# Attention and experts kernel: products, splits and loads placed anew, and a last product by halves

**Profiler page.** One profiled execution on the slowest core, in us unless ns is written; L12 is line 12 of the kernel. 1 busy time (PEld: TensorE's weight loads), 2 busy tenths in 40 slices (PEclk: granted clock), 3 DMA queues, 4 the chain that ended last, 5 costly groups with the idle time before them and its releaser, 6 DMA issues.

```text
span 161.2 us, 3399 instructions; the slowest of 8 cores (158.3 to 161.3 us)
## 1 busy us (share of the span) xinstructions
PE 147.8 (92%) x1220; PEld 127.5 (79%) x1220; DVE 106.9 (66%) x324; ACT 93.9 (58%) x186; POOL 73.2 (45%) x91
## 2 busy tenths in 40 slices
PE   6969969889699999999999999999999999899991
PEld 5758758867467788768878775889999999899990
DVE  4477459999659936998698756315766872962452
ACT  7544433568466978646697667695534617536330
POOL 8688924599938975606000001036333432733500
PEclk9999999999879999999999999999999999999999
DMA  3996969961570635751410000000000001000001
GB/s 95 197 265 173 282 142 321 303 211 27 166 209 17 193 126 194 260 156 51 165 37 0 2 6 2 0 0 4 0 0 4 2 0 65 0 4 0 0 0 65
DMA packets 15323, 15.08 MB, mean 94 GB/s; under 512 B 1771, under 2 KB 14411, under 8 KB 15307
## 3 DMA queue, kind: packets, MB, share of 16 engines
q1 hardware_dynamic: 14795, 14.03, 30.2%
q10 hardware_dynamic: 512, 0.85, 1.6%
HBM read 7.98 MB, written 0.52 MB: 53 GB/s over the span
## 4 chain that ended last, share of the span: by engine, by line
PE 69%; DVE 10%; DMA 9%; ACT 4%; SPq 2%; issue 2%; ACTq 1%; DVEq 0%
PE g_bank L884 20%; PE s_bank L884 11%; PE o_bank L1082 10%; PE t_bank L1061 9%; PE s_bank L1048 8%; PE g_bank L892 5%; DMA prob<-in_watt 4%; DMA stack_k<-w_down 3%; DMA stack_q<-wexp_stack 2%; DVE mx L708 2%; SPq L365 2%; PE g_bank L1003 2%; PE g_bank L1009 1%; ACT prob L548 1%; DVE first L824 1%
## 5 line engine op out<-in xcount | busy, mean ns | idle before, releaser
L548 ACT ACTIVATE prob<-t_bank 128x384 f32<-128x384 f32 (+1 forms) x64 | 32.6, 543 | 10.5 <-PE t_bank L1061 6.6
L1048 PE MATMUL s_bank<-stack_k,stack_q 128*128 128x256 f32 x128 | 29.1, 312 | 2.8 <-DMA stack_k<-w_down 1.4
L1061 PE MATMUL t_bank<-stack_q,stack_k 128*128 128x256 f32 x128 | 26.1, 294 | 1.6 <-DMA stack_q<-wexp_stack 1.5
L1048 PEld LDWEIGHTS s_bank<-stack_k,stack_q 128*128 128x128 f32 x128 | 19.6, 189 | 8.7 <-DVE mx L708 2.2
L1061 PEld LDWEIGHTS t_bank<-stack_q,stack_k 128*128 128x128 f32 x128 | 19.4, 191 | 3.9 <-DMA stack_q<-wexp_stack 1.7
L708 DVE TENSOR_REDUCE mx<-s_bank 128x2 f32<-128x512 f32 x32 | 20.7, 685 | 2.7 <-PE s_bank L1048 2.5
L522 POOL TENSOR_TENSOR staging_q<-raw_own,staging_q 128x512 fp32r<-128x512 f32 x10 | 12.9, 1292 | 19.3 <-ACT staging_q L624 19.1
L1082 PE MATMUL o_bank<-prob,val 128*32 128x256 f32 (+1 forms) x256 | 16.5, 383 | 0.0
L884 PE MATMUL g_bank<-act_t,w_up 128*128 128x256 f32 x120 | 16.2, 284 | 0.0
L517 POOL TENSOR_SCALAR_AFFINE_SELECT prob<-prob 128x256 f32<-128x256 f32 x32 | 13.4, 439 | 5.1 <-ACT prob L548 5.0
L884 PEld LDWEIGHTS g_bank<-act_t,w_up 128*128 128x128 f32 x120 | 15.1, 191 | 0.4 <-issue 0.4
(11 more groups left out here) (151 smaller groups left out, 286.5 us busy)
## 6 DMA issues: line engine op xcount, KB each, us to landing
stack_k<-w_down SPq DMA_DIRECT2D x24, 128.0 KB, 2.7
sums<-in_w SPq DMA_DIRECT2D x4, 512.0 KB, 4.3
raw_own<-in_w SPq DMA_DIRECT2D x4, 512.0 KB, 4.4
prob<-in_watt SPq DMA_DIRECT2D x3, 512.0 KB, 6.6
stack_q<-staging_q SPq DMA_DIRECT2D x12, 128.0 KB, 2.1
stack_q<-staging_q ACTq DMA_DIRECT2D x3, 256.0 KB, 4.4
stack_q<-staging_q SPq DMA_DIRECT2D x3, 256.0 KB, 3.5
x_in<-in_x SPq DMA_DIRECT2D x2, 256.0 KB, 4.4
```

What stands on the lines that cost most here:

```text
L548: nc.scalar.activation(prob[:, h % HALF, low:], t_bank[n % 2][:, low:], ACT.Exp, scale=HD ** -0.5) \
L1048: return nc.tensor.matmul(s_bank[g % 2][:, c * S:(c + 1) * S], stack_q[q][:, at(h), c * P:(c + 1) * P], stack_k[q][:, at(h), h % 2, :], st ...
L1061: return nc.tensor.matmul(t_bank[n % 2][:, col:col + S], stack_k[u % B][:, at(h), h % 2, c * P:(c + 1) * P], stack_q[u % B][:, at(h), :], ...
```

**Starting point.**

| what | value |
|---|---|
| time, median of 3 runs | 163.44 us (163.4 to 164.45) |
| the profiled execution's own time | 164.04 us |
| its span on the slowest core | 161.2 us |
| TensorE products (PE), busy | 147.8 us, 92% |
| weight loads of TensorE (PEld), busy | 127.5 us, 79% |
| VectorE (DVE), ScalarE (ACT), GpSimd (POOL), busy | 106.9, 93.9, 73.2 us |

**Task.**

```python
x = x + xattn(layernorm(x), ctx, ctx)
x = x + experts(layernorm(x))
# xattn: h = mha1(x, x, x), causal; then mha2(h, ctx, ctx), not causal
#   mha: q, k, v = x W + b; softmax(q k / sqrt(HD)) v; out W_o + b_o   (H = 16, HD = 16, D = 256, S = 256)
# experts: scores = x W_gate + b_gate; the two best of 8 experts, weighted by their scores
#   y_e = relu(x W1_e + b1_e) W2_e + b2_e;  out = sum over e of w_e y_e
```

**Modification.** Start ticks, jobs, value groups, splits and loads move to other ticks; nine of 22 weight splits instead of twelve are finished on GpSimd; the products that keep TensorE warm after a tick go from 12 to 19; load 3 (the first expert's pair, up and down) goes from tick 5 to tick -2 and loads 4 and 5 follow other splits. The last expert product writes its second half into another bank of PSUM, and its first half is added, and stored, by itself.

```diff
-S_START = (0, 9, 17, 25, 43, 53, 63, 71)
-T_START = (13, 22, 30, 41, 58, 66, 75, 84)
+S_START = (0, 9, 17, 25, 43, 54, 63, 71)
+T_START = (14, 22, 30, 41, 58, 66, 75, 84)
-WARM_AFTER = {-19: 6, 3: 1, 4: 1, 5: 1, 6: 1, 7: 1, 8: 1}
+WARM_AFTER = {-19: 6, -5: 1, -2: 1, 6: 4, 7: 1, 14: 1, 17: 1, 19: 2, 20: 1, 21: 1}
 JOBS_AT = {
-    -19: [("xt", 0)], -5: [("k1", 0)], -4: [("k1", 1)],
-    -3: [("q1", 0), ("q1", 1), ("xt", 1), ("foldb", 0), ("fold", 0)], -1: [("k1", 2), ("k1", 3)],
-    1: [("v1", 0)], 3: [("q1", 2)], 4: [("q1", 3)], 6: [("v1", 1)],
-    9: [("mt", 0)], 10: [("k2", 0)], 11: [("k2", 1)], 17: [("mt", 1)], 25: [("mt", 2)], 27: [("hd", 0)],
+    -19: [("xt", 0)], -6: [("k1", 0)], -4: [("k1", 1)], -3: [("q1", 0), ("q1", 1), ("foldb", 0), ("xt", 1)],
+    -2: [("fold", 0)], -1: [("k1", 2), ("k1", 3)], 1: [("v1", 0)], 2: [("q1", 2)], 3: [("q1", 3)], 5: [("v1", 1)],
+    9: [("mt", 0)], 11: [("k2", 0), ("k2", 1)], 17: [("mt", 1)], 25: [("mt", 2)], 27: [("hd", 0)], 29: [("ot", 0)],
...
-POOL_SPLITS = {3, 5, 6, 7, 8, 9, 10, 13, 15, 17, 18, 19}
+POOL_SPLITS = {2, 3, 5, 6, 7, 9, 11, 18, 19}
 SPLITS_AT = {
-    -3: [2], 2: [3], 8: [4, 5], 13: [6], 14: [7], 15: [8], 18: [9], 20: [10], 21: [11], 27: [12], 29: [13], 32: [14],
-    34: [15], 38: [16, 17], 54: [18], 56: [19], 59: [20], 67: [21],
+    -19: [2], -1: [3], 8: [4, 5], 9: [6, 7], 15: [8, 9], 20: [10], 21: [11], 27: [12], 29: [13], 32: [14], 36: [15],
+    37: [16], 43: [17], 48: [18], 58: [19], 60: [20], 66: [21],
 }
-LOADS_AT = {5: [3], 12: [4], 17: [5], 21: [6], 25: [7], 35: [8], 38: [9], 54: [10]}
+LOADS_AT = {-2: [3], 4: [4], 14: [5], 23: [6], 31: [7], 32: [8], 39: [9], 43: [10]}
-LN1_STATS, LN1_NORM = -5, -3
-CTX_SPLIT = (3, 7)
-CTX_LOAD, GATE_SPLIT, B2_REST = -2, 10, 13
-FOLDED_BIAS = 15
+LN1_STATS, LN1_NORM = -6, -2
+CTX_SPLIT = (2, 3)
+CTX_LOAD, GATE_SPLIT, B2_REST = -2, 10, 10
+FOLDED_BIAS = 10
...
 VALUES_AT = {
-    23: [0, 1], 29: [2], 30: [3], 35: [4], 42: [5], 48: [6], 52: [7], 62: [8], 68: [9], 73: [10], 74: [11],
-    83: [12], 85: [13], 88: [14], 92: [15],
+    23: [0, 1], 30: [2, 3], 35: [4], 42: [5], 48: [6], 52: [7], 64: [8], 68: [9], 74: [10, 11], 83: [12], 85: [13],
+    88: [14], 92: [15],
 }
...
             def store(q):
+                if q == B - 1:
+                    sp.wait_ge(first_added, 1)
+                    for t in range(2):
+                        if t == 1:
+                            sp.wait_ge(y_added, (E + 1) * B)
+                        sp.dma_start(out[q, t * P:(t + 1) * P, :], acc[q][:, t, :]).then_inc(out_stored, DMA_INC)
+                    return
...
                         for t in range(2):
+                            if t == 1 and number == B * E - 1:
+                                ins.then_inc(first_added, 1)
+                                dve.wait_ge(done[name], B * E)
+                                g = t_bank[0][:, :].rearrange("p (c s) -> p c s", c=2)
...
+                            to = t_bank[0] if o == 1 and half_done is not None else g
+                            last = nc.tensor.matmul(to[:, o * D:(o + 1) * D], still[:, a, c, o * P:(o + 1) * P],
...
+                    if o == 0 and half_done is not None:
+                        last.then_inc(half_done, 1)
```

More of the change, by code:

```diff
@@ L115 @@
 EARLY_SPLITS = 2
-POOL_SPLITS = {3, 5, 6, 7, 8, 9, 10, 13, 15, 17, 18, 19}
+POOL_SPLITS = {2, 3, 5, 6, 7, 9, 11, 18, 19}
 LOWS_LATER = 1
 SPLITS_AT = {
-    -3: [2], 2: [3], 8: [4, 5], 13: [6], 14: [7], 15: [8], 18: [9], 20: [10], 21: [11], 27: [12], 29: [13], 32: [14],
-    34: [15], 38: [16, 17], 54: [18], 56: [19], 59: [20], 67: [21],
-}
-LOADS_AT = {5: [3], 12: [4], 17: [5], 21: [6], 25: [7], 35: [8], 38: [9], 54: [10]}
-LN1_STATS, LN1_NORM = -5, -3
-CTX_SPLIT = (3, 7)
-CTX_LOAD, GATE_SPLIT, B2_REST = -2, 10, 13
-FOLDED_BIAS = 15
-KEYS_FILL = (35, 56)
-RESIDUAL = (25, 30)
-LN2_VAR, LN2_NORM = (84, 96), (85, 97)
+    -19: [2], -1: [3], 8: [4, 5], 9: [6, 7], 15: [8, 9], 20: [10], 21: [11], 27: [12], 29: [13], 32: [14], 36: [15],
+    37: [16], 43: [17], 48: [18], 58: [19], 60: [20], 66: [21],
+}
+LOADS_AT = {-2: [3], 4: [4], 14: [5], 23: [6], 31: [7], 32: [8], 39: [9], 43: [10]}
[3 more added lines that the diff above has]
+FOLDED_BIAS = 10
+KEYS_FILL = (32, 48)
+RESIDUAL = (22, 31)
+LN2_VAR, LN2_NORM = (82, 95), (83, 97)
 LATE = {
[3 rows of a table removed]
+    ("bw", 0), ("bw", 1), ("foldb", 0), ("hd", 2), ("hd", 6), ("k1", 0), ("k1", 3), ("k2", 0), ("k2", 1), ("mt", 3),
+    ("ot", 2), ("ot", 4), ("ot", 6), ("q1", 1), ("q1", 2), ("q2", 3), ("v1", 0), ("v1", 1), ("v2", 0), ("w2", 9),
+    ("w2", 13), ("wo", 0), ("xt", 1),
 }
@@ L272, in build @@
             sem(n) for n in ("ln1", "ln2", "ctx_high", "ctx_split", "res_ready", "y_added", "gate_step"))
+        first_half, first_added = sem("first_half"), sem("first_added")
         relu_done, hid_hi, hid_lo = (sem(n) for n in ("relu_done", "hid_hi", "hid_lo"))
@@ L434, in _ @@
                 store(q)
-            sp.wait_ge(out_stored, DMA_INC * B)
+            sp.wait_ge(out_stored, DMA_INC * (B + 1))
         @block.gpsimd
@@ L733, in evacuate @@
                     dve.wait_ge(high[name], number + 1)
+                elif (name, number) == ("w2", B * E - 1):
+                    dve.wait_ge(first_half, 1)
                 else:
@@ L877, in _, with product @@
             pe.wait_ge(ident_in, DMA_INC)
-            def product(g, weights, data, weights_stay):
+            def product(g, weights, data, weights_stay, half_done=None):
                 still, moving = (weights, data) if weights_stay else (data, weights)
@@ L883, in product @@
                         for a, b in ((HI, HI), (HI, LO), (LO, HI)):
-                            last = nc.tensor.matmul(g[:, o * D:(o + 1) * D], still[:, a, c, o * P:(o + 1) * P],
+                            to = t_bank[0] if o == 1 and half_done is not None else g
+                            last = nc.tensor.matmul(to[:, o * D:(o + 1) * D], still[:, a, c, o * P:(o + 1) * P],
                                                     moving[:, b, c, :], start=(c == 0 and a == b),
                                                     stop=(c == C2 - 1 and a == LO))
+                    if o == 0 and half_done is not None:
+                        last.then_inc(half_done, 1)
                 return last
@@ L997, in job @@
                     pe.wait_ge(hid_lo, number + 1)
-                    last = product(g, w_down[:, number % E], hid[number % HIDDEN], False)
+                    if number == B * E - 1:
+                        pe.wait_ge(exp_done, H * UNITS)
+                    last = product(g, w_down[:, number % E], hid[number % HIDDEN], False,
+                                   first_half if number == B * E - 1 else None)
                 elif name == "hd":
```

**Effect.** Run time went down by 1.3%.

The changed kernel takes 161.56 us (median of 4 runs, 161.39 to 162.17); four runs of the kernel before on the same chip have a median of 163.94 us. The ratio is 0.9866, 95% interval [0.9826, 0.9907]: 1.3% or 2.2 us faster.

The account below looks back on a forecast made before the run. TensorE was taken to bound the kernel from about 45 us on, after a ramp of waits. Terms 1.2 + 1.0 + 0.4 + 0.2 - 0.5 gave 2.3 us saved: 161.1 us predicted, between 159.2 and 163.6 us.

Parts of the forecast that it names:

- ScalarE waits for the second expert's load, and so the maxima are sent late; with the load there sooner they leave earlier: Ramp: third in_w load, issued at 32.74 us, holds ScalarE, so unit 0's second-half maxima go only at 38.60 us.
- 1.2 us from the wait at 40 to 45 us: Ramp: TensorE idles 1.83 us for the row maxima between 40 and 45 us; 1.2 us taken back.
- 0.4 us from 35 to 40 us: Ramp: TensorE idles about 0.74 us between 35 and 40 us; 0.4 us taken back.
- 1.0 us from the clock: Between 40 and 45 us the granted clock averages 0.75; 1.0 us of the lost clock taken back.
- 0.5 us charged for warming products: Seven extra warming products, 1.6 us of TensorE time, mostly in idle slots; 0.5 us charged.
- 0.2 us from the halves: At the end: by halves the last add ends about 0.2 us earlier; two stores have nearly one's landing time.
- The joined value groups: Three joined value groups move work that TensorE does anyway; gain or cost nothing.
- The way to slower that the prediction named: Early loads queue before unit 0's stacks and maxima, scores start some 2 us later: about 165.5 us; slower by over 1%: 0.10.

Follow-up runs that it names:

- longer VectorE stream: The kernel before with 16 one-column fills on VectorE at the start, where it waits for x anyway, and nothing else; ratio to before 0.9975.

**Why the prediction was right, and where its steps failed.**

The forecast was 161.1 us, faster, and 161.56 us was measured. The direction held; that the number came so close is in good part luck. Of the 2.3 us forecast, 2.1 us were to come from the ramp (the stretch to about 45 us, in which TensorE waits for transfers and splits), and most of the 2.2 us measured came from elsewhere.

The main cause is two small parts behind the ramp. From the first expert product to the end of the span the cores took 57.9 us before (58.4 and 58.7 us on two of them), 57.4 us with only the last product done by halves, and 56.6 us with, besides, the transposed gate product of the second sequence one place earlier; the changed kernel takes 56.6 to 57.0 us. All cores share these 1.3 us. The kernel with these two parts and the old order everywhere else took 0.9 us less than the kernel before (ratio 0.9945, interval [0.9904, 0.9986]). Next come 0.7 us outside the recorded span. All that lies ahead of the first expert product, the ramp included, became only 0.3 us shorter in the mean of the cores (101.9 to 101.6 us).

In the ramp the largest part that was tried is the early load of the first expert with its splits. Added to the kernel with the halves and the earlier gate product, it took the ratio to the kernel before from 0.9945 to 0.9809, 2.2 us of about 164, more than the whole new order keeps; its entries (load 3, two splits, load 5) were tried together. It sends a later load of 512 KB (load 5) out some 2 us or more ahead of the 8 KB of row maxima that TensorE needs. Before, with the load 0.02 us ahead of them on one core, the maxima took 3.90 us. In ten traces of ten kernels, eight cores each, TensorE waited 0.7 to 2.3 us for the maxima on all 34 cores where a load went out between 0.4 us ahead of them and 0.06 us behind, and on none of the 46 where the loads stood 1.8 us or more ahead and 0.2 us or more behind. Putting loads beside the maxima again, in the changed kernel, brought the wait back on all cores and cost 4 us in all.

What the meeting cost was not the wait but the clock. This is the time from the first shifted scores to the first expert product, in four kernels with the old order there (before, halves alone, halves with the earlier gate product, longer VectorE stream):

| cores | wait for the maxima, us | granted clock | to the first expert product, us |
|---|---|---|---|
| 6 | none | full throughout | 68.0 to 68.6 |
| 15 | 0.9 to 1.5 | full throughout | 67.9 to 68.1 |
| 11 | 1.1 to 2.2 | fell to 0.5 (1.2 GHz) | 69.0 to 70.5 |

A wait of up to 1.5 us at the full clock cost nothing that shows. On the cores where the clock fell after it, four of eight in the kernel before, the products that followed ran slower, and 1 us or more was lost. The two value groups took 2.3 us or more on each of those four, and 1.44 us on every core once the load was out of the way. The time is that of the slowest core, so what hits some cores counts in full: the early load took 0.9 us from the mean span and 1.9 us from the longest, each to some 0.3 us.

Step by step:

- "ScalarE waits for the second expert's load, and so the maxima are sent late; with the load there sooner they leave earlier": failed. In the kernel before ScalarE stood idle for that load 0.25 us at most, 0.13 us on core 1, from which the forecast was made. In the changed kernel the maxima leave 1.0 us later (39.08 against 38.08 us), and they land in time because no large load starts with them.
- 1.2 us from the wait at 40 to 45 us and 0.4 us from 35 to 40 us: the wait for the maxima went, but the stretch up to the first value group is only 0.13 us shorter. The first shifted scores start 1.4 us later than before (34.69 against 33.27 us), which uses up what was gained. These two terms were wrong by 1.5 us, and the first of them priced a wait that had cost nothing by itself.
- 1.0 us from the clock: 0.56 us in the value groups in the mean of the cores, 0.8 us up to the first transposed heads. A lowered clock is not the only way to long value groups: with halves alone, three cores took 2.3 us for them at the full clock, waiting for GpSimd.
- 0.5 us charged for warming products: with the six late ones taken out the ratio was 0.984 against 0.987. They cost nothing that shows and do not hold the clock either.
- 0.2 us from the halves: 0.6 us in the mean, 0.5 us on six of the eight cores. The add ends 0.14 us sooner after the last product; the rest lies between that add and the end of the span, where the last store now carries half as much. The sum had taken the landing as unchanged.
- The joined value groups (two pairs are new, not three) were taken as free, and nothing in the runs speaks against it. What grew is a wait for the heads of unit 1, from 0.3 to 0.9 us on the mean of the cores in every trace with the new order. There no groups were joined; the job that transposes these heads stands one tick ahead of the product that needs them, and stood two ticks ahead before. That this is the reason was read from the trace and not tried alone.
- Missed: the gate product of the second sequence one place earlier takes away a wait of 0.7 us, and this swap alone gave 0.9 us of mean span.
- Missed: 0.7 us lie outside the recorded span. Four warming products added to the kernel before brought the time outside from 2.5 to 1.7 us.

Together, in mean spans: halves and gate 1.2 us (159.86 to 158.62 us), the early load 0.9 us more (to 157.68 us), and 0.7 us given back by the rest of the new placement (to 158.41 us), each good to some 0.3 us, with 0.7 to 0.9 us won outside the span. The parts that were tried, without the rest, have a ratio of 0.9809 against 0.9866 of the whole; the intervals overlap a little, so it is not shown that the rest cost time in all, but neither that it gained any. Part of what it gave back is the later start of the shifted scores: with the early load alone they start at 33.70 us, as without it (33.58 us). Which entry of the tables makes them late was not tried.

The way to slower that the prediction named, loads in front of unit 0's small transfers, is real: the run with loads beside the maxima measured it (4 us above the changed kernel), and the kernel before had a milder form. The change moved the loads out of that place.

The two transfers met although different engines had issued them. The Trainium skill, "Trainium Kernel Development and Optimization", Key Constraints, says that transfers from SyncE, ScalarE and GpSimd run on the same 16 DMA engines and interleave. The trace agrees: the 8 KB from ScalarE's queue took 3.90 us beside a load from SyncE's.

**What to carry to other kernels.**

A small transfer on the critical path should be placed against the large loads by the moment at which both are issued, and not beside one: here a load 1.8 us or more ahead of it or 0.2 us behind it did no harm, one from 0.4 us ahead to 0.06 us behind made TensorE wait. Before pricing a wait, compare cores that have it with cores that do not: here it cost nothing, and the lowered clock that followed on some cores cost 1 us or more. In a program whose slowest core counts, look for what hits only some of the cores, since it shows fully in the time and weakly in a mean. When many tables change at once, add the parts one by one to the old kernel: here two small parts at the end gave more than the whole new order of the ramp, of which a few entries alone did better.

**What the runs showed of the hardware.**

The device time can hold 0.7 us that no span shows. A 16 KB packet of an instruction queue that starts behind the last recorded instruction went with 2.5 us between the longest span and the device time; without it, it was 1.7 to 1.8 us. Four more products in TensorE's stream, in a place where it idled, moved the packet into the span of the kernel before; 16 more instructions on VectorE did not, and three more on GpSimd in the changed kernel did not bring it back behind the end. The Trainium skill, "Advanced Engine Details and Errata", ISA Cache, says that an engine's instructions come in lines of 16 KB, 256 instructions. The trace agrees in the size: the page of the changed kernel has ten such packets within the span, 0.16 MB, and that of the kernel before has nine, as its tenth lies behind the end. The changed kernel first:

```profile
q8 instruction: 10, 0.16, 0.5%
```

```profile
q8 instruction: 9, 0.15, 0.4%
```

The same wait of TensorE did not lower the clock on every core: in the kernel before it waited 1.2 us for the maxima on core 2 and on core 7, and the clock fell on core 7 alone (the last number but two is the granted clock from 40 to 45 us; core 2, then core 7).

```profile
40.00:45.00 5.00, 3.60 (x45) 2.60 (x45) 3.15 (x14) 3.09 (x8) 4.68 (x8) 1.00 0.54 162
40.00:45.00 5.00, 3.77 (x36) 2.46 (x38) 3.52 (x14) 2.29 (x6) 4.22 (x7) 0.78 0.56 176
```
